# Two of eleven row tiles of an attention head weighed in two-part fp16, with GpSimd making the halves

## What was changed

For tiles 2 and 6 of every head (SPLIT) ScalarE puts the transposed tile, scaled, into its own fp32 buffer, and GpSimd splits it into an fp16 high part and an fp16 remainder. GpSimd also splits the 64 columns of Wh of each head. TensorE multiplies these tiles later, in fp16 (`weigh_split`): high part by both halves of Wh side by side (130 columns), and remainder by the high half (65 columns). The other nine tiles stay in fp32. The last block of 128 is cut to its 74 real rows or columns in several matmuls. ScalarE copies the sums out of PSUM (`raw`), VectorE only takes reciprocals, and GpSimd adds the extra term and multiplies (`normalise`). The scaling of a head's destination row by the leak factor moves from VectorE to ScalarE (`leak`). The last half of the last head is still taken by VectorE.

```diff
+SPLIT = (2, 6)
+WH_SCALE = 2.0 ** -20
...
-            for t in range(T):
-                pool.wait_ge(o_done, 7 * t + 4)
-                nc.gpsimd.tensor_tensor(r_x[:, t, :], r_x[:, t, :], brow[:], ALU.add).then_inc(b4_added, 1)
+
+            def normalise(h, half, t0, nt):
+
+                e = enc[:, t0:t0 + nt, bass.ts(h, HD)]
+                return nc.gpsimd.tensor_tensor(e, e, rs_raw[:, half, 0:nt].unsqueeze(2).broadcast_to([P, nt, HD]), ALU.mult)
+
+            def split_wh(h):
+
+                if h == 0:
+                    pool.wait_ge(wh_ready, T)
+                    pool.wait_ge(x2_ready, T)
+                    pool.wait_ge(pad_ready, 8)
+                if h >= 2:
+                    pool.wait_ge(f_done, 2 * (h - 1))
+                w, parts = Wh[:, :, bass.ts(h, 1), 0:HD].rearrange("p t h d -> p t (h d)"), wh_parts[h % 2]
+                ch(nc.gpsimd.tensor_copy(parts[:, :, 1, 0:HD], w))
+                nc.gpsimd.tensor_tensor(parts[:, :, 0, 0:HD], w, parts[:, :, 1, 0:HD], ALU.subtract).then_inc(wp_ready, 1)
+
+            def split_p(h, k):
+
+                f = 2 * h + k
+                pool.wait_ge(pt_ready, h * T + SPLIT[k] + 1)
+                if f:
+                    pool.wait_ge(f_done, f)
+                ch(nc.gpsimd.tensor_copy(PF[:, 0, :], PF32))
+                nc.gpsimd.tensor_tensor(PF[:, 1, :], PF32, PF[:, 0, :], ALU.subtract).then_inc(pf_lo, 1)
+
+            ch = Chain(pool, pool_d)
+            split_wh(0)
+            for h in range(H):
+                split_p(h, 0)
+                if h:
+                    pool.wait_ge(rec_ready, 2 * h)
+                    e = enc[:, SPLIT[1], bass.ts(h - 1, HD)]
+                    ch(nc.gpsimd.tensor_tensor(e, e, enc_lo[:, 1, :], ALU.add))
+                    normalise(h - 1, 1, TA, T - TA).then_inc(norm_done, 1)
+                for t in range(h, T, H):
+                    pool.wait_ge(pt_ready, h * T + TA)
+                    nc.gpsimd.tensor_tensor(r_x[:, t, :], r_x[:, t, :], brow[:], ALU.add).then_inc(b4_added, 1)
+                split_p(h, 1)
+                pool.wait_ge(rec_ready, 2 * h + 1)
+                e = enc[:, SPLIT[0], bass.ts(h, HD)]
+                ch(nc.gpsimd.tensor_tensor(e, e, enc_lo[:, 0, :], ALU.add))
+                normalise(h, 0, 0, TA).then_inc(norm_done, 1)
+                if h + 1 < H:
+                    split_wh(h + 1)
...
-            def take_pt(n, s):
-                act.wait_ge(pt_ps, n + 1)
-                if later(n):
-                    act.wait_ge(o_done, n - 1)
+            def take_pt(hp, s):
+                first = isinstance(hp, int) and hp == 0
+                hh, t = divmod(s, T)
+                act.wait_ge(pt_ps, hp * 2 * T + s + 1)
                 b = 3 * (s % 2)
-                nc.scalar.activation(PT[:, s % 2, :], ps[:, b:b + 3, :].rearrange("p b i -> p (b i)")[:, 0:NP],
-                                     ACT.Copy).then_inc(pt_ready, 1)
+                src = ps[:, b:b + 3, :].rearrange("p b i -> p (b i)")[:, 0:NP]
+                if t in SPLIT:
+                    f = SPLIT.index(t)
+                    if not (first and hh == 0 and f == 0):
+                        act.wait_ge(pf_lo, 4 * hp + 2 * hh + f)
+                    nc.scalar.activation(PF32, src, ACT.Copy, scale=P_SCALE).then_inc(pt_ready, 1)
+                else:
+                    u = s - 2
+                    while u >= 0 and u % T in SPLIT:
+                        u -= 2
+                    if u >= 0:
+                        act.wait_ge(o_done, 2 * WHOLE * hp + WHOLE * (u // T) + whole(u % T + 1))
+                    elif not first:
+                        act.wait_ge(o_done, 2 * WHOLE * hp + u + 1)
+                    nc.scalar.activation(PT[:, s % 2, :], src, ACT.Copy).then_inc(pt_ready, 1)
...
+            def raw(h, half, bank, t0, nt):
+
+                src = ps[:, bank, HW:(nt + 1) * HW].rearrange("p (t d) -> p t d", t=nt)
+                nc.scalar.activation(enc[:, t0:t0 + nt, bass.ts(h, HD)], src[:, :, 0:HD], ACT.Copy, scale=wh_back[:])
+                nc.scalar.activation(enc_lo[:, half, :], ps[:, bank, 0:HD], ACT.Copy, scale=wh_back[:])
+                return nc.scalar.activation(rs_raw[:, half, 0:nt], src[:, :, HD], ACT.Copy)
+
+            def leak(h, hh, loads):
+                act.wait_ge(ld_d[hh], 16 * loads)
+                nc.scalar.activation(drow[:, hh, 1, :], drow[:, hh, 0, :], ACT.Copy, scale=LEAK).then_inc(leak_ready, 1)
...
+                    if t == 5 and not (first and hh == 0):
+                        act.wait_ge(o_done, (2 * hp + hh) * WHOLE)
+                        act.wait_ge(f_done, 2 * (2 * hp + hh))
+                        if not (first and hh == 1):
+                            act.wait_ge(norm_done, 2 * (2 * hp + hh - 1))
+                        raw(2 * hp + hh - 1, 1, 7, TA, T - TA).then_inc(enc_b, 1)
+                    if t == 6 and hh == 0:
+                        leak(2 * hp + 1, 1, hp + 1)
+                    if t == 6 and hh == 1 and not ends:
+                        leak(2 * hp + 2, 0, hp + 2)
+                    if t == 9:
+                        act.wait_ge(o_done, (2 * hp + hh) * WHOLE + whole(TA))
+                        act.wait_ge(f_done, 2 * (2 * hp + hh) + 1)
+                        if not (first and hh == 0):
+                            act.wait_ge(norm_done, 2 * (2 * hp + hh) - 1)
+                        raw(2 * hp + hh, 0, 6, 0, TA).then_inc(enc_a, 1)
...
+            dve.wait_ge(wh_ready, T)
+            for bank in (2, 5):
+                v.memset(ps[64:P, bank, (T - 1) % KD * P:((T - 1) % KD + 1) * P], 0.0).then_inc(pad_ready, 1)
+            dve.wait_ge(x2_ready, T)
+            for w in wh_parts:
+                v.memset(w[:, :, :, HD:HW], 0.0).then_inc(pad_ready, 1)
+            dve.wait_ge(pad_ready, 6)
+            for w in wh_parts:
+                v.memset(w[:, :, 1, HD:HW], 1.0).then_inc(pad_ready, 1)
...
-                        dve.wait_ge(ld_d[hh], 16 * (hp + 1))
-                        ch(v.tensor_scalar(drow[:, hh, 1, :], drow[:, hh, 0, :], LEAK, None, ALU.mult))
+                        dve.wait_ge(leak_ready, 2 * hp + hh + 1)
                     if not (first and s < 2):
                         dve.wait_ge(p_ready, n - 1)
                     ch(v.scalar_tensor_tensor(out=G[:, b, :], in0=drow[:, hh, 0, :], scalar=es_pair[:, s:s + 1],
                     if t == T - 1:
                         dve.wait_ge(g_ready, n + 1)
                         v.memset(junk[:], 0.0).then_inc(d_used, 1)
-                    if t == 9:
-                        dve.wait_ge(o_done, (2 * hp + hh) * T + TA)
-                        take_enc(ch, 2 * hp + hh, 6, 0, TA).then_inc(enc_a, 1)
+                    if t == 10:
                         dve.wait_ge(enc_a, 2 * hp + hh + 1)
-                    if t == 3 and not (first and hh == 0):
-                        dve.wait_ge(o_done, (2 * hp + hh) * T)
-                        take_enc(ch, 2 * hp + hh - 1, 7, TA, T - TA).then_inc(enc_b, 1)
+                        v.reciprocal(rs_raw[:, 0, 0:TA], rs_raw[:, 0, 0:TA]).then_inc(rec_ready, 1)
+                    if t == 7 and not (first and hh == 0):
                         dve.wait_ge(enc_b, 2 * hp + hh)
-                if first:
-                    ch(v.nop())
+                        v.reciprocal(rs_raw[:, 1, 0:T - TA], rs_raw[:, 1, 0:T - TA]).then_inc(rec_ready, 1)
...
-            def weigh(n, s, h, hh, t):
+            def weigh(n, s, h, t):
                 pe.wait_ge(pt_ready, n + 1)
                 if t == 0 and later(h + 1):
                     pe.wait_ge(enc_a, h)
-                if t == TA and later(h + 1):
+                if t == SPLIT[1] + 1 and later(h + 1):
                     pe.wait_ge(enc_b, h)
-                bank, c0 = (6, t * HW) if t < TA else (7, (t - TA) * HW)
+                bank, c0 = (6, (t + 1) * HW) if t < TA else (7, (t - TA + 1) * HW)
+                w = rows(t)
                 for j in range(T):
-                    last = mm(ps[:, bank, c0:c0 + HW], PT[:, s % 2, bass.ts(j, P)],
-                              Wh[:, j, bass.ts(h, 1), :].rearrange("p h d -> p (h d)"), start=(j == 0), stop=(j == T - 1))
+                    r = rows(j)
+                    last = mm(ps[0:w, bank, c0:c0 + HW], PT[0:r, s % 2, j * P:j * P + w],
+                              Wh[0:r, j, bass.ts(h, 1), :].rearrange("p h d -> p (h d)"), start=(j == 0), stop=(j == T - 1))
                 last.then_inc(o_done, 1)
+
+            def weigh_split(h, hh, k):
+
+                if k == 0:
+                    pe.wait_ge(wp_ready, h + 1)
+                pe.wait_ge(pf_lo, 2 * h + k + 1)
+                bank, t0 = ((6, 0), (7, TA))[k]
+                c0 = (SPLIT[k] - t0 + 1) * HW
+                both = ps[:, bank, 0:2 * c0].rearrange("p (c d) -> p c d", c=2)[:, :, 0:HW]
+                num = ps[:, bank, c0:c0 + HW]
+                wp = wh_parts[hh]
+                for j in range(T):
```

(113 more changed lines are left out.)

## The computation

```python
Wh = jnp.einsum('nf,hfd->hnd', x, W)
e_src = jnp.einsum('hnd,hd->hn', Wh, a1)
e_dst = jnp.einsum('hnd,hd->hn', Wh, a2)
e = jax.nn.leaky_relu(e_src[:, :, None] + e_dst[:, None, :], ALPHA)
e = jnp.where(adj[None] > 0, e, NEG)
att = jax.nn.softmax(e, axis=-1)
h = jnp.einsum('hnm,hmd->hnd', att, Wh)
h = jax.nn.elu(h)
enc = jnp.transpose(h, (1, 0, 2)).reshape(x.shape[0], -1)
...          # four small linear layers, then the fourth layer, attention over the same matrix
```

## The kernel as it stood

| | before |
|---|---|
| median of 3 runs (lowest, highest) | 977.18 us (976.45, 977.96) |
| the profiled execution: time, span | 980.87 us, 978.7 us |
| mean granted TensorE clock | 0.982 |
| 351.7 to 657.6 us (most of the heads): TensorE busy | 305.8 of 305.8 us |
| VectorE, ScalarE, GpSimd busy there | 291.8, 226.9, 19.0 us |
| L1060 and L1063, 88 times each: mean | 1.697 us, 1.587 us |

### Profiler output for the unedited kernel

The page is one execution under the profiler, slowest core; times in us unless marked ns, Lnnn a source line. Parts: engine busy times, 40 slices in busy tenths (PEclk is TensorE's granted clock), DMA queues, the critical chain, the costliest instruction groups (busy, mean ns, idle before and its releaser), DMA issues.

```text
span 978.7 us, 15981 instructions
## 1 busy us (share of the span) xinstructions
PE 923.8 (94%) x6107; PEld 630.8 (64%) x6107; DVE 717.2 (73%) x1358; ACT 418.7 (43%) x422; POOL 38.6 (4%) x39
## 2 busy tenths in 40 slices
PE   1999999999999789999999999998998999999994
PEld 1444454444445389999999999996444665565541
DVE  5598964306545599999999999978587466776773
ACT  3681451002211267777777777776332212112110
POOL 0010000000000000000000000000000100000000
PEclk9999979999999989999999999999999999999996
DMA  9587120005120320000000000001000001121110
GB/s 369 235 181 289 60 108 1 0 1 185 58 85 28 100 90 29 1 30 30 2 29 17 12 28 0 0 0 58 0 1 1 29 22 58 40 78 39 40 50 17
DMA packets 17930, 58.71 MB, mean 60 GB/s; under 512 B 2187, under 2 KB 3083, under 8 KB 17886
## 3 DMA queue, kind: packets, MB, share of 16 engines
q1 hardware_dynamic: 17310, 55.22, 15.6%
q0 software_dynamic: 576, 2.88, 1.6%
HBM read 51.35 MB, written 3.87 MB: 56 GB/s over the span
## 4 chain that ended last, share of the span: by engine, by line
PE 75%; DVE 12%; issue 2%; ACT 2%; DMA 1%; DVEq 0%; ACTq 0%
PE ps L1425 22%; PE ps L1353 20%; PE ps L1301 16%; PE ps L1438 11%; PE ps L1468 2%; DVE r_s L872 1%; PE ps L1569 1%; DVE bns L853 1%; PE ps L1491 1%; DVE bns L888 1%; DVE r_x L885 1%; DVE r_st L864 1%; PE ps L1326 1%; DVE r_x L858 1%; DMA r_st<-in_adj_dram 1%
## 5 line engine op out<-in xcount | busy, mean ns | idle before, releaser
L1425 PE MATMUL ps<-r_s,r_st 128*128 (+1 forms) x1936 | 226.0, 273 | 0.0
L1425 PEld LDWEIGHTS ps<-r_s,r_st 128*128 128x128 f32 x1936 | 223.3, 192 | 0.0
L609 ACT ACTIVATE r_st<-ps 128x1408 f32<-128x1408 f32 x88 | 118.3, 1344 | 79.3 <-PE ps L1438 79.2
L1060 DVE SCALAR_TENSOR_TENSOR r_at<-r_at,es_pair 128x1354 f32<-128x1354 f32 x88 | 149.4, 1697 | 3.7 <-ACT r_at L621 1.1
L1063 DVE CUSTOM_DVE_ANT_0 r_at<-r_at,r_s 128x1354 f32<-128x1354 f32 x88 | 139.6, 1587 | 3.8
L1353 PE MATMUL ps<-r_y,r_s 128*128 (+3 forms) x924 | 107.1, 277 | 0.8 <-DVE r_s L1175 0.8
L1353 PEld LDWEIGHTS ps<-r_y,r_s 128*128 128x128 f16 x924 | 68.9, 98 | 38.1 <-DVE r_s L1175 1.0
L1353 PE MATMUL ps<-r_at 128*128 128x512 f16 x363 | 82.6, 387 | 3.1 <-DVE r_at L1205 3.1
L1301 PE MATMUL ps<-r_xs,r_s 128*128 128x512 f16 x363 | 80.8, 387 | 0.0
L1301 PE MATMUL ps<-r_y,r_at 128*128 128x512 f16 x363 | 80.0, 379 | 0.0
L1438 PE MATMUL ps<-ident,r_at 128*128 128x128 f32 x484 | 61.5, 277 | 7.1 <-ACT r_at L621 7.1
(11 more groups left out here) (242 smaller groups left out, 1038.0 us busy)
## 6 DMA issues: line engine op xcount, KB each, us to landing
r_st<-in_adj_dram SPq DMA_DIRECT2D x22, 677.0 KB, 4.0
r_s<-in_adjT_dram SPq DMA_DIRECT2D x3, 2112.0 KB, 19.4
r_at<-e_dst_rows SPq DMA_DIRECT2D x8, 677.0 KB, 3.8
r_st<-in_adj_dram SPq DMA_DIRECT2D x6, 704.0 KB, 6.1
r_xs<-in_adj_dram SPq DMA_DIRECT2D x5, 704.0 KB, 6.2
r_y<-in_xT_dram SPq DMA_DIRECT2D x4, 704.0 KB, 8.2
r_x<-in_x_dram SPq DMA_DIRECT2D x1, 2816.0 KB, 16.4
out_dram<-r_x SPq DMA_DIRECT2D x10, 256.0 KB
```

The lines of the kernel that those rows point to most:

```text
L609: nc.scalar.activation(PT[:, s % 2, :], ps[:, b:b + 3, :].rearrange("p b i -> p (b i)")[:, 0:NP], ACT.Copy).then_inc(pt_ready, 1)
L1060: ch(v.scalar_tensor_tensor(out=G[:, b, :], in0=drow[:, hh, 0, :], scalar=es_pair[:, s:s + 1], in1=drow[:, hh, 1, :], op0=ALU.add, op1=ALU ...
L1425: last = mm(ps[:, bank, c0:c0 + HW], PT[:, s % 2, bass.ts(j, P)], Wh[:, j, bass.ts(h, 1), :].rearrange("p h d -> p (h d)"), start=(j == 0) ...
```

## Measured

New time over old: 1.0597, so slower.

The changed kernel takes 1036.38 us (median of 4 runs, 1032.78 to 1038.81) against 977.57 us before: a ratio of 1.0597, with a 95% interval of 1.0567 to 1.0627. It is 59 us slower. Executions more than 1.5% above the fastest of the same kernel stay out of the ratios.

The account below looks back on a forecast made before the run. TensorE bounded the heads before at 39.7 us; VectorE would bound them after at about 49: 8 x (49 - 39.7) = +74 us, less 2 or 3 at the ends, giving 1049 us, range 1020 to 1080.

Parts of the forecast that it names:

- The main cause: In the heads, each new GpSimd operation should cost VectorE its own length; VectorE then needs about 49 us a head.
- the exclusion: GpSimd's operations and VectorE's operations with two SBUF inputs stop each other; 1.01 us lost to a 512-element operation.
- Each operation costs its own length: One of VectorE's two-input operations is nearly always running, so each new GpSimd operation costs VectorE its full duration.
- The bound moves from TensorE (39.7 us a head) to VectorE: In the heads, VectorE becomes the bound at about 49 us a head: 8 x (49 - 39.7) = +74 us.
- GpSimd's share: Per head, 4350 elements and bias rows cost VectorE about 9.9 us, copies to fp16 3 to 7 us more.
- The mis-sized term: What GpSimd's operations add to VectorE's time in a head, at about 2 ns an element for two inputs.
- The copies to fp16: GpSimd's 3520 extra elements a head, with no measured price; estimated at 0.9 to 2 ns each, 3 to 7 us.
- The normalisation: 832 elements a head on GpSimd, counted among 4350 elements priced at about 2 ns each.
- the ends: The time outside the heads' sum: 2 or 3 us taken off the +74 us.
- The gain on TensorE: Two split tiles weighed in about 1.3 us each, not 2.40, save some 2.2 us a head, leaving 37.5 us.
- The way to the other side: GpSimd's accesses fall mostly into gaps or cost VectorE under 4 us a head; about 960 us; faster had chance 0.06.

## Looking back

### Why the prediction was right, and where its sizes were off

**The main cause, that each new GpSimd read is paid by VectorE, was forecast and is shown.** The changed kernel took 1036.4 us where the kernel before took 977.6. In its profile VectorE's two operations per tile take 2.13 and 2.03 us on average instead of 1.63 and 1.56 undisturbed, 85 us in all. With the copies and subtractions of the tile taken off GpSimd, and all else in place, the kernel took 976.2 us; with fills of 1.27 us in their place, which only write, 979.9 us and no operation lengthened by them; the kernel before with only those copies and subtractions added took 1031.7 to 1048.4 us, though nothing in the heads used their results. So the exclusion is enough by itself for a slowdown of this size, and without the 1408-element reads the slowdown is gone. What it did to TensorE's clock is not the cause in the changed kernel, since VectorE was busy 360.6 of 366.0 us there. "Each operation costs its own length" held for the long ones; the additions of 64 elements cost VectorE nothing.

**The bound moves from TensorE (39.7 us a head) to VectorE: right.** The forecast gave VectorE 35.5 us a head without GpSimd's share; the trace gives (370.3 - 85.1)/8 = 35.7 us, where 370.3 us is VectorE's time for the eight heads and 85.1 its lengthening. With GpSimd's share a head took 46.3 us, where about 49 was forecast.

**The mis-sized term is what GpSimd costs VectorE: 13.5 us a head forecast, 85.1/8 = 10.6 measured.** The forecast priced two-input operations at 2 ns an element from one row of 512 elements. The trace of the changed kernel gives 0.96 us for 512 elements and 2.54 to 2.60 for most subtractions of 1408, 1.9 and 1.8 ns an element: right within a tenth. The copies to fp16 were priced by a guess at 0.9 to 2 ns an element, 3 to 7 us a head, and the sum took 3.6 of them without a reason. They cost 1.04 to 1.12 us for 1408 elements and 0.46 for 704, 2.6 us a head and below even the low end; with the middle of the guess the forecast would have been some 11 us higher, so its nearness is in part luck. The normalisation was put at 2 ns for each of 832 elements, 1.7 us a head, and cost 0.8: its products over 320 elements cost 0.45 us each.

The forecast of 1049 us was 13 us high: 8 x (49 - 46.3) = 22 us too much in the heads, less about 9 at the ends. There 2 to 3 us had been taken off, and 6 came on: before the change VectorE had passed the heads in 313.3 us and not 8 x 39.7 = 318, since it ran ahead of TensorE at the start (4 us; its first head took 37.6), and the medians lie 58.8 us apart where the two profiled spans lie 56.5 (2 us).

The Trainium skill, in GPSIMD Engine Reference, under "3.1 Elementwise — side-by-side cycle accounting", puts an addition with two inputs near 2.6 cycles an element and small bodies bound by the port at 1.03. At its 1.2 GHz that would be an estimate of 3.05 us for the subtraction of 1408 elements, and of 1.2 us for the copy if it is such a body. In the trace, from the end of the VectorE operation that each waited for to its own end, the copy issued at 517.93 us took 1.29 us and the subtraction behind it 2.68. The copy is near the estimate, the subtraction is lower, and the measurement decides.

**The gain on TensorE: right in direction, too small.** Forecast were 2.2 us a head, 18 us in all, and 960 us if GpSimd cost nothing. With every new GpSimd operation cut to two elements the kernel took 956.1 us, 22 us less than the one before. A split tile is weighed in 0.97 us and not the 1.3 forecast: an fp16 matmul of 65 columns took about 0.03 us (504.65 to 504.68), half of what one of 128 does. Leaving out the padding, for which the forecast had no term, shortens the last tile of each head from 2.40 to 1.50 us. By these starts TensorE saves 2 x 1.43 + 0.90 = 3.8 us a head; only 22/8 = 2.8 of them show, and an estimate for the rest is VectorE, which needed 36.8 us a head in that kernel where TensorE's tiles make 39.6 - 3.8 = 35.8.

**The way to the other side did not open, and its limit was set too high.** The forecast wanted GpSimd to cost VectorE less than 4 us a head, then TensorE would bound at 37.5 us and the time be about 960. By its own sum VectorE would need up to 35.5 + 4 = 39.5 us, above 37.5, so only about 2 us were free. With the copies and subtractions of the tile off GpSimd, the smaller operations that stayed (split of Wh, extra term, normalisation, bias rows) lengthened VectorE's by 88 x (0.200 + 0.147) = 30.5 us, 3.8 us a head, and the kernel took 976.2 us: the whole gain was gone. The new ones among them cost the difference between 976.2 and 956.1 us, 2.5 us a head.

### What to carry to other kernels

Before work goes to an idle GpSimd, look at what VectorE runs beside it: where VectorE is nearly full with operations that have two inputs in SBUF, GpSimd's reading operations are added to VectorE's own time, and an idle GpSimd is not a free engine. Count them there, at about 1.8 ns an element with two inputs and 0.7 to 0.8 ns for a copy to fp16 here, against the room that VectorE has under the new bound (by the forecast's terms 37.5 - 35.5 = 2 us a head in this kernel; 3.8 used up the whole gain). Writes alone were free, and ScalarE could write the fp16 high part straight from PSUM without a VectorE operation taking longer.

### What the runs showed of the hardware

A GpSimd operation that waits gets its turn at the end of the VectorE instruction in progress, though VectorE has the next one ready: at 522.09 us in the changed kernel VectorE's instruction sat for 2.54 us behind a subtraction that had been issued 1.4 us earlier.

TensorE's clock fell, and cost time of its own, in a kernel where VectorE's stalls had left gaps in TensorE's work. In the kernel before, TensorE had no gaps in the heads and a granted clock of 1.00 from 400 us on. With GpSimd's copies and subtractions added and gaps of about a tenth (50.8 of 55 us busy from 560 to 615 us, at a granted clock of 1.00) the mean granted clock was 0.57 from 615 to 690 us (0.50, the 1.2 GHz level, from 620 to 680), a full tile's weighing took 4.6 us by the starts instead of 2.40, and TensorE, though no longer the bound by its work, became so again for 75 us, in the one execution traced. In the changed kernel the clock was 0.91 from 345 to 711 us and fell to 0.52 from 620 to 630, where VectorE was still busy 9.87 of 10 us. That the gaps are what lowers the clock is a reading of these rows and not tested by itself.
